# Three instead of four C products per tile on GpSimd in the last chunk of a selective scan

**Trace summary.** How to read it: one execution, slowest core, us unless ns; L and a number is a source line. 1 busy time by engine, 2 the same in 40 slices (tenths; PEclk the granted TensorE clock), 3 DMA queues, 4 the chain that set the end, 5 groups by cost and what they waited for, 6 DMA issues and landing times. The chain is left out here.

```text
span 2849.8 us, 27439 instructions
## 1 busy us (share of the span) xinstructions
PE 2617.7 (92%) x6576; PEld 1178.4 (41%) x6576; DVE 2171.5 (76%) x2767; ACT 1528.4 (54%) x2593; POOL 2184.9 (77%) x1270
## 2 busy tenths in 40 slices
PE   6889998999999999999999999986769999999998
PEld 3334333443433344443434344332324446665443
DVE  3699899999989999998999999899625431223666
ACT  3747656765965676596567668555321112221443
POOL 0799999999999999999999999999506550002763
PEclk9999999999999999999999999999989999999999
DMA  4423511131131122113113111300045435886542
GB/s 143 178 81 103 190 34 52 44 135 56 45 143 41 52 70 110 56 41 139 46 52 109 70 59 34 134 30 19 27 178 200 133 123 164 273 270 225 167 128 84
DMA packets 130502, 301.76 MB, mean 106 GB/s; under 512 B 22848, under 2 KB 23104, under 8 KB 125856
## 3 DMA queue, kind: packets, MB, share of 16 engines
q1 hardware_dynamic: 96928, 243.61, 25.3%
q0 software_dynamic: 25088, 39.59, 4.1%
q10 hardware_dynamic: 8320, 16.78, 1.6%
HBM read 243.05 MB, written 101.19 MB: 121 GB/s over the span
## 5 line engine op out<-in xcount | busy, mean ns | idle before, releaser
L480 POOL TENSOR_TENSOR h_buf<-dtu,b_bc 128x1024 f32<-128x1024 f32 x512 | 1197.3, 2361 | 19.0 <-issue 8.0
L858 PE MATMUL y_p<-h_buf,ident 128*128 128x512 f32 x2048 | 975.2, 608 | 77.0 <-POOL h_buf L493 74.0
L662 ACT ACTIVATE a_p<-dts,par 128x512 f32<-128x512 f32 x1024 | 662.5, 680 | 419.9 <-DVE h_buf L1019 348.9
L493 POOL TENSOR_TENSOR h_buf<-h_buf,c_bc 128x1024 f32<-128x1024 f32 x256 | 603.6, 2358 | 43.4 <-DVE h_buf L1008 32.8
L858 PEld LDWEIGHTS y_p<-h_buf,ident 128*128 128x128 f32 x2048 | 386.5, 194 | 594.4 <-issue 441.3
L1008 DVE TENSOR_TENSOR_SCAN h_buf<-a_p,state,h_buf 128x512 f32<-128x512 f32 x256 | 313.2, 1267 | 28.7 <-POOL h_buf L480 18.3
L1008 DVE TENSOR_TENSOR_SCAN a_p<-a_p,state,h_buf 128x512 f32<-128x512 f32 x256 | 314.4, 1274 | 18.4 <-POOL h_buf L480 14.3
L1008 DVE TENSOR_TENSOR_SCAN a_p<-a_p,h_buf 128x512 f32<-128x512 f32 x256 | 299.0, 1214 | 28.6 <-POOL h_buf L480 18.0
L1008 DVE TENSOR_TENSOR_SCAN h_buf<-a_p,h_buf 128x512 f32<-128x512 f32 x256 | 297.3, 1206 | 27.3 <-ACT a_p L662 12.0
L1019 DVE TENSOR_TENSOR h_buf<-a_p,c_bc 128x1024 f32<-128x1024 f32 x256 | 311.7, 1218 | 3.3
L790 PE MATMUL hid_p<-xnt,wp 128*128 128x512 f32 x448 | 217.5, 608 | 26.5 <-DVE edge L982 17.1
(11 more groups left out here) (178 smaller groups left out, 3210.0 us busy)
## 6 DMA issues: line engine op xcount, KB each, us to landing
b_bc<-bc_scratch SPq DMA_DIRECT2D x64, 512.0 KB, 9.1
c_bc<-bc_scratch SPq DMA_DIRECT2D x64, 512.0 KB, 8.9
we<-in_wexp SPq DMA_DIRECT2D x32, 1024.0 KB, 7.0
wp<-in_wpack SPq DMA_DIRECT2D x66, 256.0 KB, 2.7
xe_scratch<-xft ACTq DMA_DIRECT2D x8, 2048.0 KB, 7.6
xe<-xe_scratch SPq DMA_DIRECT2D x32, 512.0 KB, 3.8
ye_scratch<-yo POOLq DMA_DIRECT2D x32, 512.0 KB, 7.4
wg<-in_wgate SPq DMA_DIRECT2D x56, 256.0 KB, 2.7
```

The lines of the kernel that those rows point to most:

```text
L480: nc.gpsimd.tensor_tensor(h_buf[:, g % RING], dtu[:, e % 2, :].unsqueeze(1).to_broadcast((P, GN, CH)), b_bc[:, g * GN:(g + 1) * GN, :], AL ...
L493: nc.gpsimd.tensor_tensor(h_buf[:, g % RING], h_buf[:, g % RING], c_bc[:, g * GN:(g + 1) * GN, :], ALU.mult).then_inc(g_cp, 1)
L662: nc.scalar.activation(bank_of(g, k), dts[:, e % 2, :], ACT.Exp, scale=a_neg[:, e, n:n + 1]).then_inc(a_exp, 1)
L858: mm = nc.tensor.matmul(y_p[:], ident[:], h_buf[:, g % RING, k, :], start=False, stop=(g == NG - 1 and k == GN - 1))
```

**Timings so far.**

| what | value |
|---|---|
| time, median of three runs | 2851.03 us (2850.27 to 2857.24) |
| profiled execution | 2851.49 us, span 2849.8 us |
| TensorE busy | 2617.7 us (92%) |
| GpSimd busy | 2184.9 us (77%) |
| VectorE busy | 2171.5 us (76%) |
| ScalarE busy | 1528.4 us (54%) |
| GpSimd input terms, 512 | 1197.3 us, 2361 ns each |
| GpSimd C products, 256 | 603.6 us, 2358 ns each |
| VectorE C products, 256 | 311.7 us, 1218 ns each |

**Computes.**

```python
def _L0_attn_ref(input_states, W_in, conv_kernel, conv_bias, W_x, W_dt, b_dt, W_out, A_log, D):
    proj = jnp.einsum('blh,he->bel', input_states, W_in)
    hidden, gate = jnp.split(proj, 2, axis=1)
    ...
    dt, Bm, Cm = jnp.split(ssm_p, [TR, TR + N], axis=-1)
    dts = jax.nn.softplus(jnp.einsum('blr,re->ble', dt, W_dt) + b_dt)
    A = -jnp.exp(A_log.astype(jnp.float32))
    dA = jnp.exp(dts[..., None] * A[None, None])
    dBu = dts[..., None] * Bm[:, :, None, :] * hs_ble[..., None]

    def step(state, inp):
        a, bu, c = inp
        state = a * state + bu
        y = jnp.einsum('ben,bn->be', state.astype(dtype), c)
        return (state, y)
    ...
    y = (scan_out + hidden * D[None, :, None]) * jax.nn.silu(gate)
    return jnp.einsum('bel,eh->blh', y, W_out)

x = x + _layernorm(_L0_attn_ref(_layernorm(x, axis=-1), ...), axis=-1)
x = x + _layernorm(_L0_ffn_ref(_layernorm(x, axis=-1), ...), axis=-1)
```

**Modification.** In the last chunk alone GpSimd makes the C products of groups 0, 2 and 4 of each tile, and VectorE those of groups 1, 3, 5, 6 and 7. In the seven other chunks GpSimd keeps groups 0, 2, 3 and 5. The counts that the waits are built on, the place that each scan writes to, and what the decays wait for follow the new list in that chunk. For the whole kernel, eight C products pass from GpSimd to VectorE.

```diff
 POOL_GROUPS = [(0, 2, 3, 5)] * ET
+LAST_GROUPS = [(0, 2, 4)] * ET
...
+        def groups(ch, e):
+            return LAST_GROUPS[e] if last(ch) else POOL_GROUPS[e]
+
         def c_count(ch, e, g):
 
             in_chunk = sum(len(q) for q in POOL_GROUPS)
-            mine = sum(len(q) for q in POOL_GROUPS[:e]) + sum(q <= g for q in POOL_GROUPS[e])
+            mine = sum(len(groups(ch, k)) for k in range(e)) + sum(q <= g for q in groups(ch, e))
             return ch.at(ET * NG - in_chunk, e * NG + g + 1 - mine), ch.at(in_chunk, mine)
 
         def wait_c_product(eng, ch, e, g):
             dve, pool = c_count(ch, e, g)
-            if g in POOL_GROUPS[e]:
+            if g in groups(ch, e):
                 eng.wait_ge(g_cp, pool)
             else:
                 eng.wait_ge(v_cp, dve)
...
                     if s >= 2:
                         pe, pg = divmod(s - 2, NG)
-                        if pg in POOL_GROUPS[pe]:
+                        if pg in groups(now, pe):
                             c_product(now, pe, pg)
...
-                    if user is not None and pg in POOL_GROUPS[pe]:
+                    if user is not None and pg in groups(user, pe):
                         act.wait_ge(v_scan, user.at(ET * N, pe * N + pg * GN + k + 1))
                     elif user is not None and k == 0:
                         act.wait_ge(v_cp, c_count(user, pe, pg)[0])
...
-                    V.tensor_tensor_scan(h if g in POOL_GROUPS[e] else bank_of(g, k), bank_of(g, k), h,
+                    V.tensor_tensor_scan(h if g in groups(ch, e) else bank_of(g, k), bank_of(g, k), h,
                                          state[:, e, n:n + 1] if ch.half else 0.0,
                                          ALU.mult, ALU.add).then_inc(v_scan, 1)
...
-                    if g not in POOL_GROUPS[e]:
+                    if g not in groups(now, e):
                         c_product(now, e, g)
```

More of the change, by code:

```diff
@@ L524, in c_product_left @@
                 for g in (NG - 2, NG - 1):
-                    if g in POOL_GROUPS[ET - 1]:
+                    if g in groups(ch, ET - 1):
                         c_product(ch, ET - 1, g)
```

**Effect.**

| | before | with the change |
|---|---|---|
| median of five runs | 2852.34 us (2850.27 to 2857.24) | 2838.92 us (2837.88 to 2842.29) |
| span of the profiled execution | 2849.8 us | 2836.9 us |
| first input product on GpSimd begins | 78.72 us | 75.96 us |
| first scan of the last chunk begins | 1807.46 us | 1804.42 us |
| its last C product on VectorE begins | 2038.09 us | 2025.86 us |

A forecast was written before the change was run, and what follows sets the result against it. GpSimd was taken to limit the last chunk, with VectorE limiting it after the change. 18.5 us of lost waits less 9.8 us of work gives at most 8.7; with 2 us left over, 6.5 off 2851.0: 2844.5 us, range 2840.5 to 2851.

The forecast's parts named there:

- The limit passes from GpSimd to VectorE: Last chunk: GpSimd's 235.8 busy us become about 217, VectorE's 217.1 about 227, so the stretch can't shrink by 18.8 us.
- At most 8.7 us: Last chunk: ceiling on the gain, VectorE's 18.5 us of lost waits less 9.8 us for eight C products.
- 2 us of waits left over: Last chunk: 2 us of waits remain, at its start and where VectorE also finishes the chunk before.
- The end stays on VectorE's last C product: Last chunk's end, at 2038.09 us before: still VectorE's last C product; output projection, norm and expert stage move earlier unchanged.
- The range: Whole kernel: 2840.5 to 2851 us around the forecast of 2844.5 us.
- Within 0.3%: Whole kernel: time changes by less than the 0.3% bound (8.6 us); chance 0.72, against faster 0.2 and slower 0.08.
- The way to the other side: Last chunk: VectorE's 18.5 us of waits stay and 9.8 us of work add, giving 2861 us; slower had chance 0.08.

The follow-up runs named there:

- the one with two groups: Changed kernel, but in the last chunk GpSimd makes only the C products of groups 0 and 4; scan 231.32 us, 0.9996 of the kernel before.

**Why the prediction was wrong in its size and right in its mechanism.**

The main cause: in the last chunk GpSimd was the limit, and VectorE waited 18.5 us for its input terms. With eight C products gone from GpSimd these waits fell to 0.9 us, while VectorE's busy time rose by 8.2 us, so the chunk's scan, from its first scan to its last C product on VectorE, became 9.19 us shorter, 230.63 to 221.44 us. It repeated: the changed source with the old list in the last chunk had 230.54 us there, and a second profile of the changed kernel 221.49 us. Taking a further eight products off GpSimd brought the scan back to 231.32 us, so VectorE is the limit now.

Who waited for whom on VectorE in that stretch, with total, number and longest, in the kernel before and then in the changed one:

```profile
engine line waited for: us in total, times, longest us
DVE a_p L1008 <- POOL h_buf L480: 10.8, 8, 2.2
DVE h_buf L1008 <- POOL h_buf L480: 7.7, 12, 0.9
```

```profile
DVE h_buf L1012 <- POOL h_buf L484: 0.6, 1, 0.6
DVE a_p L1012 <- POOL h_buf L484: 0.3, 1, 0.3
```

And four rows of VectorE's timeline without a wait, from the second profile of the changed kernel:

```profile
1814.64 2.45 DVE L1012 TENSOR_TENSOR_SCAN h_buf<-a_p,state,h_buf 128x512 f32<-128x512 f32 x2
1817.01 2.44 DVE L1012 TENSOR_TENSOR_SCAN a_p<-a_p,state,h_buf 128x512 f32<-128x512 f32 x2
1819.48 1.22 DVE L1023 TENSOR_TENSOR h_buf<-a_p,c_bc 128x1024 f32<-128x1024 f32 x1
1820.62 0.68 DVE L1002 TENSOR_TENSOR dts<-misc_p,dts 128x512 f32<-128x512 f32 x1
```

- **The limit passes from GpSimd to VectorE, and the gain is VectorE's lost wait less its new work, not the 18.8 us taken off GpSimd.** This held. GpSimd lost 18.8 us of work and now waits 7.5 us for VectorE's scans, so that about half of what left it, 9.2 us, became shorter time.
- **At most 8.7 us, from 18.5 us of waits less eight products at 1.22 us.** This step failed first, and not at the price of a product. In the rows above a pair of scans ahead of other scans moves VectorE on by 2.37 us, a pair ahead of its C product by 2.47 and the product by 1.14, so that the product adds 2.47 + 1.14 - 2.37 = 1.24 us; the second eight products cost as much, (231.32 - 221.44) / 8 = 1.24 us each. What was sized too small is the wait. A scan that follows another without a wait begins 0.08 us before the record ahead of it ends (1817.01 against 1814.64 + 2.45 = 1817.09), and one that waits loses that overlap on top of its idle time. Twenty waits became two. The eight products' records add up to 9.8 us, but VectorE's busy time, which counts overlapped time once, rose by only 8.17 us: the 1.6 us between are 0.09 us for each of the eighteen waits that went.
- **2 us of waits left over.** Too many: the waits for GpSimd that were left came to 0.9 us, 0.6 ahead of the chunk's first scan and 0.3 in its last tile. Where VectorE also finishes the chunk before, and the forecast expected some of them, there was none; it was busy for 28.56 of 29.01 us in such a tile. The forecast's own terms, 8.7 less 2, also make 6.7 us and not 6.5. At their measured sizes, 17.4 us that VectorE idles less (21.5 to 4.2 us) and 8.2 us that it is busy longer, they make 9.2 us.
- **The end stays on VectorE's last C product, and what follows moves as it is.** This held: 3.73 us of sums against 3.96, and 807.31 us behind the last gating product against 807.75.
- **The range.** A further 2.8 us of the 12.9 us between the first two profiles lay ahead of the change and were luck: GpSimd's first product began at 75.96 us instead of 78.72. Over eight profiles it began between 76.0 and 81.0 us with the same program up to the last chunk, and in the second pair of profiles (the changed source with the old list, and the changed kernel again) the one with the old list was the earlier by 2.0 us. The forecast gave the stretches outside the chunk no spread. Without the start both pairs of profiles differ by 10.1 to 10.2 us, which is 2840.8 us from the 2851.0 that the forecast started from, only just inside its range of 2840.5 to 2851; the measured 2838.92 us, against 2852.34 us, is outside, and five more runs of the changed kernel had a median of 2840.62 us, against 2853.02. Of the 13.4 and 12.4 us between these medians 2 to 3 us stay open, and 1.2 us of the 11.4 against the changed source with the old list.
- **"Within 0.3%" as the likeliest outcome** rested on 8.7 us being a ceiling just at the bound of 8.6 us. The ceiling was not one, and the time fell by 0.49%, with an interval of 0.37 to 0.61%.
- **The way to the other side, that waits stay as they were and the new work lies on top, 2861 us**, didn't come about: of 18.5 us of waits 0.9 were left.

The Trainium skill, "Perfetto Trace Analysis", section "Optimizing Scalar/DVE Operations", warns that moving work between these two engines might not help, since they share an SBUF port. This case's trace shows no cost of that kind: GpSimd's C product took 2355 ns before and 2351 after, beside a fuller VectorE, and VectorE's 1221 and 1222 ns, with one of its two inputs in PSUM.

The Trainium skill, "GPSIMD Engine Reference", section "3.1 Elementwise — side-by-side cycle accounting", has GpSimd at 1.96 times VectorE's time for an addition of two float32 inputs of 2048 elements. The trace comes close: 2355 against 1221 ns for a product of 1024 elements per partition, 1.93 times.

**What to carry to other kernels.**

Where two engines share the work of a stage, price a shift on the engine that receives it: the gain is the waits that it loses less the work it takes on, and it ends when that engine is full. Take the cost of an instruction from the distance between starts in the timeline with it and without it, here 1.24 us for a C product, and count for each wait that goes, beside its idle time, the overlap that it had prevented, here 0.09 us; and judge such a shift over the whole stage, since a lead of two slots carries time from one tile to another, so gains of single tiles don't add up. Before an effect of a few microseconds is put down to a change, compare the stretch it acts on with the starts of several executions.

**What the runs showed of the hardware.**

The first 80 us aren't the same in each execution, and TensorE's granted clock is part of it. The last 24 matmuls of the first projection follow a wait of about 3 us for a weight load; the kernel before, then the changed one, then the one with two groups, as windows over these matmuls:

```profile
39.17:52.69 13.52, 13.52 (x24) 5.56 (x24) 5.28 (x12) 3.08 (x6) 0.00 (x0) 0.78 0.12 39
```

```profile
40.43:51.00 10.57, 10.57 (x24) 4.48 (x24) 5.56 (x12) 3.08 (x6) 0.00 (x0) 1.00 0.16 50
```

```profile
41.38:54.93 13.55, 13.55 (x24) 5.56 (x24) 5.68 (x12) 3.08 (x6) 0.00 (x0) 0.78 0.15 39
```

At a granted clock of 1.00 they took 10.57 us, at a mean of 0.78 between its two levels (1.2 and 2.4 GHz) 13.5 us. The wait ahead of them was 3.35 us in the kernel before and 3.05 us in the changed one. The kernel before began them 1.26 us earlier, at 39.17 against 40.43 us, and ended them 1.69 us later; its next sixteen matmuls took 9.88 us against 8.80, another 1.08 us. Together that is the 2.76 us by which the changed kernel's first product on GpSimd was earlier in the first pair of profiles. The length of the wait doesn't tell which it will be: over the eight profiles the 24 matmuls took 10.57 us in three and 12.01 to 13.55 us in five, and a wait of 3.40 us (groups 0, 2 and 3 on GpSimd) stood ahead of 10.57 us, one of 2.94 us (two groups) ahead of 13.55.

A lower clock also cost the kernel with the new list in tiles 2, 3 and 4 alone 2.84 us at the end of the scan: the last twelve matmuls, which lay on the path, took 8.26 us at a mean granted clock of 0.65, against 5.42 us at 1.00 in the kernel before, behind the same wait of 3.22 us for GpSimd.
